# Gate rows by products with spread weights in the first stage, and a tail with split heads and maxima

## The diff under test

In the first stage the gate weights are spread on VectorE over 16 blocks of 128 x 128 with zeros between, so that products with the turned tokens as the moving operand accumulate the gate rows straight in PSUM, 128 x 128 for half of the pairs; the ScalarE copies and the second transposes go. The chain of gates runs twice, once for each half of the pairs, the first time among the normalisations. GpSimd's first four roots move ahead of or between its masks, its constants move back, and the spread gates of pairs 2 to 7 are all made ahead of the loop. The queries of pairs 2 to 7 are made by ScalarE. The decay products of pair p + 2 come after the scaling of pair p. The conversions for later stages move between the first two decay products.

In the tail, the heads of the last pair are issued in two halves, one ahead of the second turn of probabilities; most of the maximum is taken earlier, the last parts from the untransposed tokens. The maximum over the partitions goes by a TensorE transpose, a VectorE maximum of one row and a product with ones. GpSimd runs one unused all-reduce in the meantime, and its second one stays.

```diff
-        lstm_t = work[:, 3072:3328]
-        lstm_ig, lstm_z, lstm_e, lstm_lf, lstm_cs, lstm_g, lstm_G, lstm_m = (
-            work[0:64, 3328 + PT * k:3328 + PT * k + PT] for k in range(8))
+        gate_rows = work[:, 6400:8480]
...
-            stats(0)
-            stats(1)
-            v.wait_ge(ident_made, 1)
-            fold = small[0:64, 0:32]
-            v.tensor_tensor(fold, ident[0:64, 0:32], ident[0:64, 32:64], ALU.add)
-            v.tensor_tensor(qmask[:], quarter[:, 0:2], quarter[:, 2:4], ALU.add)
-            v.drain()
-            v.reduce_sum(tsel[0:64, :], fold.rearrange("p (t h) -> p t h", h=4), AX)
-            v.reduce_sum(hsel[0:64, :], fold.rearrange("p (t h) -> p h t", h=4), AX)
-            v.drain()
-            v.tensor_scalar(neg_hsel[0:64, :], hsel[0:64, :], -1.0, None, ALU.mult)
-            v.drain().then_inc(selectors_made, 1)
-            stats(2)
-            v.wait_ge(weights_in[0], 16)
-            gw = w("gates").rearrange("p (k n) -> p k n", k=3)
-            v.tensor_tensor(gw[:, 1, :], gw[:, 1, :], gw[:, 2, :], ALU.add).then_inc(gates_merged, 1)
+            def gates_spread():
+
+                v.wait_ge(weights_in[0], 16)
+                gw = w("gates").rearrange("p (k a h) -> p k a h", k=3, h=4)
+                for k in range(2):
+                    own = gate_rows[:, 1024 * k:1024 * k + 1056].rearrange("p (t x) -> p t x", x=132)[:, :, 0:P] \
+                        .rearrange("p t (a x) -> p t a x", x=32)[:, :, :, 0:4]
+                    part = gw[:, k:k + 1, :, :].to_broadcast([P, 8, 4, 4])
+                    if k == 0:
+                        v.tensor_copy(own, part)
+                    else:
+                        v.tensor_tensor(own, part, gw[:, 2:3, :, :].to_broadcast([P, 8, 4, 4]), ALU.add) \
+                            .then_inc(gates_merged, 1)
...
+            def magnitudes(f):
+                here = slice(P * f, P * f + P)
+                v.wait_ge(rows_taken, f + 1)
+                v.scalar_tensor_tensor(out=lstm_e[:, here], in0=lstm_z[:, here], scalar=-1.0, in1=lstm_z[:, here],
+                                       op0=ALU.mult, op1=ALU.max).then_inc(abs_made, 1)
...
+            def scans(f):
+                here = slice(P * f, P * f + P)
+                z, e, lf, cs_, ig, sg, sG = (t[:, here] for t in (lstm_z, lstm_e, lstm_lf, lstm_cs, lstm_ig, lstm_g,
+                                                                  lstm_G))
+                v.wait_ge(ln_made, f + 1)
+                v.scalar_tensor_tensor(out=lf, in0=z, scalar=0.0, in1=e, op0=ALU.min, op1=ALU.subtract)
+                v.drain()
+                v.tensor_tensor_scan(cs_, restart[0:64, here], lf, 0.0, ALU.mult, ALU.add)
+                v.tensor_tensor(ig, ig, lf, ALU.add)
+                v.drain()
+                v.tensor_tensor(sg, ig, cs_, ALU.subtract).then_inc(g_made, 1)
+                v.drain()
+                v.tensor_tensor_scan(sG, restart_neg[0:64, here], sg, -NEG, ALU.add, ALU.max)
+                v.drain()
+                v.tensor_tensor(lstm_rhs[32:64, f, :, :, :],
+                                lstm_G[32:64, here].rearrange("p (b q) -> p b q", b=2)[:, :, None, :]
+                                .to_broadcast([32, 2, 4, S]),
+                                neg_hsel[32:64, None, :, None].to_broadcast([32, 2, 4, S]), ALU.mult) \
+                    .then_inc(rhs_made, 1)
+                v.tensor_tensor(lstm_m[0:32, here], lstm_cs[0:32, here], lstm_G[0:32, here], ALU.add) \
+                    .then_inc(m_made, 1)
...
+            for c in range(4):
+                stats(c)
             apply(0)
             apply(1)
-            stats(3)
-            for p in range(2, PAIRS):
-                apply(p)
-            v.scalar_tensor_tensor(out=lstm_center.rearrange("p (h e) -> p h e", h=4),
-                                   in0=quarter[:, :, None].to_broadcast([P, 4, 32]), scalar=-1.0 / 32,
-                                   in1=ident[:].rearrange("p (h e) -> p h e", h=4), op0=ALU.mult, op1=ALU.add) \
-                .then_inc(center_made, 1)
-            v.wait_ge(rest_in, 96)
-            v.tensor_scalar(lstm_ow.rearrange("p (u d) -> p u d", u=2), row("out_w"), 1.0, None, ALU.add) \
-                .then_inc(ow_made, 1)
-            v.wait_ge(consts_made, 1)
-            v.reduce_sum(headmask8[:], headmask[:].rearrange("p (g j) -> p j g", j=8), AX)
-            v.tensor_copy(lensf[:], lens_i)
-            v.tensor_copy(ternw[:], tern_i)
-            v.drain()
-            v.tensor_scalar(ternw[:], ternw[:], -1.0, None, ALU.add)
-            v.tensor_scalar(neg_mask[:], mask_u8, -NEG, None, ALU.mult)
-            v.tensor_tensor(neg_len[:].rearrange("p (b k) -> p b k", k=S),
-                            iseq[:, None, :].to_broadcast([P, B, S]),
-                            lensf[:, :, None].to_broadcast([P, B, S]), ALU.is_ge)
+            gates_spread()
+            apply(2)
+            apply(3)
+            selectors()
+            apply(4)
+            apply(5)
+            magnitudes(0)
+            apply(6)
+            scans(0)
+            apply(7)
+            magnitudes(1)
+            scans(1)
+
+        def gates_taken_by(act, f):
+
+            here = slice(P * f, P * f + P)
+            act.wait_ge(gates_filled, f + 1)
+            act.activation(lstm_z[:, here], gates_banks[f][64:P, 0:P], ACT.Identity, bias=w("gate_bias")[64:P, 1:2])
+            act.activation(lstm_ig[:, here], gates_banks[f][0:64, 0:P], ACT.Identity, bias=w("gate_bias")[0:64, 0:1]) \
+                .then_inc(rows_taken, 1)
+
+        def logarithms_by(act, f):
...
-                        bk = gates_banks[f][:, 0:P].rearrange("p (g d t h) -> p g d t h", g=2, d=2, t=8)
-                        ins = pe.matmul(bk[:, :, :, t, :],
+                        ins = pe.matmul(gates_banks[f][:, 0:P], gate_rows[:, 1024 * k + P * t:1024 * k + P * t + P],
                                         (ctxT_all if k else xT_all)[:, PT * p + P * u:PT * p + P * u + P],
-                                        gw[:, k, :, :, :], start=(k == 0), stop=(k == 1))
+                                        start=(t == 0 and k == 0), stop=(t == 7 and k == 1))
...
-            def gates_turned(f):
-
-                pe.wait_ge(gates_taken, f + 1)
-                for k in range(2):
-                    ins = pe.transpose(rows_bank[:, PT * k + P * f:PT * k + P * f + P],
-                                       lstm_t[:, P * f + 64 * k:P * f + 64 * k + 64], ident[:])
-                ins.then_inc(rows_filled, 1)
...
-            pe.wait_ge(m_made, 1)
-            for f in range(2):
-                ins = pe.transpose(em_bank[:, 32 * f:32 * f + 32], lstm_m[0:32, P * f:P * f + P], ident[0:32, 0:32])
-            ins.then_inc(em_filled, 1)
             for p in range(PAIRS):
+                if p in (0, 2):
+                    f = p // 2
+                    pe.wait_ge(m_made, f + 1)
+                    pe.transpose(em_bank[:, 32 * f:32 * f + 32], lstm_m[0:32, P * f:P * f + P], ident[0:32, 0:32]) \
+                        .then_inc(em_filled, 1)
...
+            def queries(p):
+
+                act.wait_ge(xt_stored, p + 2)
+                act.wait_ge(inputs_used, p)
+                for h in range(2):
+                    act.activation(lstm_q[p % 2][:, h, :], cols(xT_all, p), ACT.Copy, scale=qmask[:, h:h + 1])
+                act.drain().then_inc(staged, 1)
...
+                if p + 2 < PAIRS:
+                    queries(p + 2)
...
+            def converts():
+
+                v.wait_ge(rest_in, 96)
+                v.tensor_scalar(lstm_ow.rearrange("p (u d) -> p u d", u=2), row("out_w"), 1.0, None, ALU.add) \
+                    .then_inc(ow_made, 1)
+                v.tensor_copy(lensf[:], lens_i)
+                v.tensor_copy(ternw[:], tern_i)
+                v.drain()
+                v.tensor_scalar(ternw[:], ternw[:], -1.0, None, ALU.add)
+                v.wait_ge(consts_made, 1)
+                v.reduce_sum(headmask8[:], headmask[:].rearrange("p (g j) -> p j g", j=8), AX)
+                v.tensor_tensor(neg_len[:].rearrange("p (b k) -> p b k", k=S),
+                                iseq[:, None, :].to_broadcast([P, B, S]),
+                                lensf[:, :, None].to_broadcast([P, B, S]), ALU.is_ge)
+
             decayed(0)
+            converts()
+            decayed(1)
             for p in range(PAIRS):
                 v.drain()
-                if p + 1 < PAIRS:
-                    decayed(p + 1)
                 sums(p)
                 if p >= 1:
                     residual(p - 1)
-                elif p == 0:
+                else:
                     masks()
                 scale(p)
+                if p + 2 < PAIRS:
+                    decayed(p + 2)
+                elif p + 2 == PAIRS:
+                    v.tensor_scalar(neg_mask[:], mask_u8, -NEG, None, ALU.mult)
...
+            for p in range(2, PAIRS):
+                spread(p)
```

(91 more changed lines are left out.)

84 lines of the change are left out of this document (39 added, 45 removed).

## The program it belongs to

```python
# first block, q = layernorm(x), k = v = ctx, 4 heads of 32
ig = einsum('bsf,hf->bsh', [q, k, v], igate_w) + igate_b;  fg likewise
log_fg = log_sigmoid(fg);  cs = cumsum(log_fg)
log_D = where(ltr, cs - shifted(cs).T, -inf) + ig.T
D = exp(log_D - max(log_D));  C = (q @ k.T / sqrt(32)) * D
h = C / (max(|sum(C)|, exp(-max(log_D))) + 1e-8) @ v     # then normalised by head, scaled by 1 + out_w
x = x + h
...
# last feed-forward: both inputs are rounded to 16 bits with one scale for the whole tensor
x_sim = quantize_a16(layernorm(x))        # scale = 32767 / max(|.|) over all 2048 x 128
hidden = gelu(x_sim @ W_in_sim + b_in)
out = quantize_a16(hidden) @ W_out_sim + b_out
```

## Baseline

| what | value |
|---|---|
| median of 3 runs | 1141.75 us (1138.97 to 1147.09) |
| the profiled execution | 1144.12 us, span 1142.4 us |
| PE, DVE, ACT, POOL busy | 88%, 69%, 48%, 21% |
| gate products and transposes on PE (L544, L564, L554) | 14.23 to 32.50 us |
| two gate products (L544) | every 0.43 us: 15.36, 15.80, 16.23 |
| first POOL operation after the memsets (L2747), the first transpose (L564) | starts at 10.15, at 14.23 |
| one pair of the loop in the first stage (start of L845 to start of L845) | 62.88, 69.31, 75.75 us |
| comparison for neg_len (L518), DVE | 2.28 us, starts at 26.60 |
| last attention heads (L2299) to the first scale of the last block (L2506) | 1085.53 to 1101.10 us |
| maximum over the last 256 tokens (L2553), DVE | 0.41 us |
| up products of the last feed-forward (L2490), PE | 14.20 us from 1103.79 |
| granted TensorE clock: 14.0 to 31.5, 49 to 72, 72 to 96, 1089 to 1104, 1104 to 1126 us | 1.00, 0.78, 0.64, 0.67, 1.00 |

### Its profile

The page is one execution under the profiler, slowest core; times in us unless marked ns, Lnnn a source line. Parts: engine busy times, 40 slices in busy tenths (PEclk is TensorE's granted clock), DMA queues, the critical chain, the costliest instruction groups (busy, mean ns, idle before and its releaser), DMA issues.

```text
span 1142.4 us, 33229 instructions
## 1 busy us (share of the span) xinstructions
PE 1004.6 (88%) x12392; PEld 805.7 (71%) x12392; DVE 788.7 (69%) x1883; ACT 549.8 (48%) x1051; POOL 240.6 (21%) x253
## 2 busy tenths in 40 slices
PE   5688999988999997899989999988999988878778
PEld 4457888865777775678867877766778776555536
DVE  6476776566777777455487677657776678887767
ACT  1224444553666553434355656545556553444533
POOL 4474222121233220323010000000000012234300
PEclk9968999998999998899999999999999999999979
DMA  9300000000000000000000000000000000000001
GB/s 368 133 2 1 0 0 0 1 1 3 1 0 0 0 0 1 1 1 0 1 2 1 0 0 0 2 2 2 0 0 0 1 1 1 1 1 0 1 1 37
DMA packets 5924, 16.20 MB, mean 14 GB/s; under 512 B 729, under 2 KB 4962, under 8 KB 5218
## 3 DMA queue, kind: packets, MB, share of 16 engines
q1 hardware_dynamic: 5858, 15.29, 3.4%
HBM read 14.24 MB, written 1.05 MB: 13 GB/s over the span
## 4 chain that ended last, share of the span: by engine, by line
PE 56%; DVE 15%; issue 13%; DVEq 9%; POOL 3%; ACT 3%; POOLq 1%; ACTq 0%
PE banks L1742 8%; PE banks L1815 5%; PE banks L1787 5%; PE banks L1449 4%; PE banks L917 3%; PE banks L1144 3%; PE banks L1775 3%; PE banks L1492 2%; PE banks L1803 2%; PE banks L1364 2%; PE banks L1566 2%; DVE xn L341 1%; PE banks L1479 1%; POOL small L845 1%; PE banks L1532 1%
## 5 line engine op out<-in xcount | busy, mean ns | idle before, releaser
L1750 ACT ACTIVATE work<-banks 128x512 f32<-128x512 f32 x128 | 74.9, 600 | 70.6 <-PE banks L1742 70.6
L363 POOL TENSOR_TENSOR rstd<-var,nhalf 128x2 f32<-128x2 f32 x64 | 45.0, 703 | 297.5 <-DVE var L334 289.8
L1345 ACT ACTIVATE work<-work 128x1024 f32<-128x1024 f32 x64 | 67.9, 1061 | 45.5 <-DVEq L1341 28.1
L1742 PE MATMUL banks<-xT_all,weights 128*128 (+1 forms) x384 | 86.2, 380 | 2.3 <-ACT work L1864 1.8
L1898 DVE TENSOR_TENSOR work<-banks,neg_mask 128x512 f32<-128x512 f32 x64 | 40.7, 685 | 62.4 <-PE banks L1775 60.8
L1742 PEld LDWEIGHTS banks<-xT_all,weights 128*128 128x128 f32 x384 | 71.5, 190 | 13.7 <-ACT work L1864 2.6
L955 ACT ACTIVATE work<-banks,weights 128x256 f32<-128x256 f32 x128 | 53.7, 473 | 55.8 <-PE banks L907 54.9
L1371 ACT ACTIVATE work<-banks 128x512 f32<-128x512 f32 x128 | 67.7, 604 | 13.9 <-PE banks L1364 7.9
L1815 PEld LDWEIGHTS banks<-weights,work 128*128 128x128 f32 x512 | 58.4, 191 | 14.8 <-ACT work L1864 14.8
L917 PE MATMUL banks<-weights,work 128*128 128x128 f32 x512 | 63.1, 276 | 4.8 <-DVE work L1035 4.4
L917 PEld LDWEIGHTS banks<-weights,work 128*128 128x128 f32 x512 | 60.9, 191 | 9.0 <-ACT work L955 7.6
(11 more groups left out here) (341 smaller groups left out, 2301.4 us busy)
## 6 DMA issues: line engine op xcount, KB each, us to landing
weights<-wpack SPq DMA_DIRECT2D x1, 5381.5 KB, 31.4
weights<-wpack SPq DMA_DIRECT2D x1, 2060.0 KB, 12.4
weights<-wpack SPq DMA_DIRECT2D x1, 2049.0 KB, 16.8
weights<-wpack SPq DMA_DIRECT2D x1, 1160.5 KB, 19.1
x_all<-x_in SPq DMA_DIRECT2D x2, 512.0 KB, 4.8
ctxT_all<-ctxT_in SPq DMA_DIRECT2D x1, 1024.0 KB, 6.2
out<-x_all SPq DMA_DIRECT2D x8, 128.0 KB, 1.8
rows<-rows_in SPq DMA_DIRECT2D x1, 832.0 KB
```

Source lines behind the costliest of these rows:

```text
L1345: act.activation(sm[:, u, :], sm[:, u, :], ACT.Exp, scale=scale).then_inc(h["exp"].sem, 1)
L1742: ins = pe.matmul(bank(ring.bank(f"qk{c}"))[:, j * PT:(j + 1) * PT], wt[:, 2 * (c % 4) + j, :], cols(src, p), start=True, stop=True)
L1750: act.activation(dst.rearrange("p c t -> p (c t)"), bank(ring.bank(f"qk{c}")), ACT.Copy) \
```

## A guess before measuring

Three short stretches were taken to be bound by chains of small instructions. Savings of 5 us (front), 5.5 (loop) and 3 (tail) summed to 13.5, giving 1128 us, range 1118 to 1137.

## Timing with the edit

Change in run time: -1.3%.

The changed kernel takes 1128.94 us (median of 4 runs, 1125.87 to 1131.57) against 1142.6 us for the kernel before (1138.97 to 1147.09): a ratio of 0.987, 95% interval 0.9846 to 0.9894, 13.7 us less. The profiled execution has a span of 1127.3 us against 1142.4.

A forecast was written before the change was run, and what follows sets the result against it.

The forecast's parts named there:

- Front: Gates to first exponents: first half's chain hidden among normalisations saves 6 us, earlier transposes 1, about 2 given back; net 5.
- exponents can follow the last gate product by about 2 us: End of the gates: with the first half's chain hidden among the normalisations, exponents start sooner, 6 us saved.
- TensorE's first transposes: Start of the kernel: transposes begin when the identity is there, ahead of the selectors, worth about 1 us.
- VectorE's new order: Before the loop: scans between two normalisations and the 2.28 us comparison after the first decay product give back about 2 us.
- The price of a gate product: Gates: old product takes about 0.21 us, set by weight load, so streaming 128 columns hardly adds TensorE time.
- Loop: Pairs: queries on ScalarE give 1.0 us, decay products stand under the root; 0.8 us net for each of 7, 5.5.
- Tail: Last block: earlier heads save 0.8 us, a shorter maximum 1.5, fewer steps before the all-reduce about 1; together 3.3.
- One unused product fewer: Tail: one warming product fewer on TensorE perhaps loses 0.5 us of the 3.3 saved there.
- Should stay as it was: Everything outside the three short stretches was to stay unchanged.
- The way to slower: Pair stays 6.4 us at half clock, VectorE's inserted work eats front's gain, last products lose 5 us: 1147 us.

## Review

### Why the prediction was right

The forecast was 1128 us; measured were 1128.94 and, run again, 1128.2. The main cause is the first stage, with shorter turns of its loop over pairs and earlier exponents: the expert stage behind it started its down products at 88.03 us instead of 98.47, 10.4 us earlier, where the forecast's two terms, front 5 and loop 5.5, had 10.5. The tail gave 4.0 us where 3.3 was forecast, and the products behind it lost 1.4 of them. But the two terms of the first stage were each off and made up for one another, and the stage's end wanders by 3 us between kernels with the same code, so that the hit to within 1 us is luck.

- **Front (forecast 5).** The step "exponents can follow the last gate product by about 2 us" held: they began 1.2 us after the last gate product (30.60), at 31.84 instead of 39.20 us, 7.4 earlier, and GpSimd's first power of the loop (the -0.5 that a pair waits for) came 6.8 earlier (43.29 for 50.13). TensorE's first transposes came 1.5 us earlier, forecast 1. The term seems mis-sized by the 2 us that VectorE's new order was to give back, of which only 0.6 show between exponents and power. But in the six kernels with the new first stage that power came between 42.36 and 44.67, and in the other kernel with the old one at 48.49, so the lead is anything from 3.8 to 7.8 us, and 5 lies in it. It could have been more: TensorE stood idle 3.67 us behind the scans (prefix sums and running maximum of the first half) that VectorE does ahead of the last normalisation, and with the scans moved behind it the exponents started at 26.45 and the stage ended 2.9 us earlier.
- **The price of a gate product** was misread. The old kernel issues two instructions for each, 0.21 us apart, so it cost 0.43 us, up to the last one at 30.90; the spread product first cost the same and from 18.2 to 23.1 us 0.22. That TensorE's time would hardly grow was right for a wrong reason.
- **Loop (forecast 0.8 us for each of 7 pairs).** The mechanism was right: VectorE's normalisation and GpSimd's queries hold each other up. With the queries alone put back on GpSimd a pair went from 5.17 to 6.00 us, and the normalisation from 0.61 to as much as 1.43. With the order of the decay products alone undone it was 5.66. The pair gained 1.27 us, more than forecast; the count was wrong. Of the seven periods between powers only three gained that much, and from the first power to the last only 3.7 us were gained (42.77 to 39.04). The last two pairs had no queries before either (5.65 and 5.07 us) and took 5.72 and 6.19 after. The 6.19 come from the change's place for neg_mask, a mask of 1.23 us that VectorE makes for a later stage: ahead of a normalisation, where it also stretched GpSimd's product for the pair from 0.72 to 1.77. With neg_mask taken out of the loop, the last pair took 5.13 or 5.14 in three kernels.
- **What the loop's term left out** is TensorE's clock. A pair of the kernel before took 6.43 or 6.44 us whether the granted clock was 0.50 or 0.93, so its length did not hang on TensorE. In the new order VectorE's decay products stand ahead of the normalisation and wait for TensorE: a pair took 5.17 us at a granted clock of 1.00, but 6.47 to 6.68 at 0.50 in four of the kernels tried, where the old order took 5.94 in the one such period there is. So the gain of the order seems to turn into a loss at the low level. In the second period of the changed kernel (6.21 us at 0.50) VectorE's sums waited 0.84 us behind products of TensorE, and in the sixth (5.72) its decay products waited 0.55.
- **Tail (forecast 3.3).** From the last exponentials to the reciprocal of the scale the profiles show 19.18 and 15.22 us, 4.0 less; with the tail alone changed it was 15.55. The reciprocal behind the heads came 1.5 us closer (7.04 to 5.51 us after the exponentials' start), forecast 0.8. That is as much as the clock makes alone: the 64 products of the heads took 3.61 us at a granted clock of 0.50 before, where those of the pair ahead took 2.05 at 1.00, and the two halves after ran at 1.00. That splitting them saved anything beyond that is not shown. From the normalised last pair to the scale it took 3.0 us less (6.08 to 3.04), forecast 2.5. Not foreseen: VectorE's bias addition now stands beside GpSimd's last root, which took 1.33 us for 0.69, 0.6 given back.
- **One unused product fewer (forecast: 0.5 lost).** These products only keep TensorE's clock up ahead of the last feed-forward. From the reciprocal of the first scale to the second maximum it took 19.59 us for 18.18, but a kernel with the new first stage and the old tail, three unused products and all, had 19.55. So the count of the products does not explain it. The granted clock in the first 4.2 us of the up products differs: 1.00 before, 0.59 in that kernel, 0.77 after the change. Without the two unused products left there the stretch took 20.43.
- **The rest of the kernel.** "Should stay as it was" holds for its code, not for its time: the lead over the kernel before is 10.4 us at the end of the first stage, 9.9 at 266 us and 12.6 at 1053. These 12.6, with 4.0 from the tail and 1.4 lost behind it, are the 15.1 us by which the profiled executions differ. With the first stage alone changed the lead shrank from 9.9 to 6.7 us in the same stages, and the median gave 7.1 us (ratio 0.9925, 0.9897 to 0.9952); the tail alone gave 1.4 (0.999, 0.9969 to 1.001). Why the halves do not add up to 13.7 was not settled. The end of the first stage itself lay between 87.2 and 90.3 us in six kernels that share its code. The forecast's error of 1 us is smaller than that.
- **The way to slower** did not happen as a whole, but its first step did in part: it said that TensorE at half clock would keep a pair at 6.4 us, and one period of the changed kernel took 6.21; in another kernel with the same loop three in a row took 6.60 to 6.68, and its first stage ended at 90.29 us. The front's gain was not eaten, and the products of the last block lost 1.4 us, not 5.

### What to carry to other kernels

Cost a VectorE operation on two SBUF tensors beside a GpSimd operation as nearly one after the other (0.61 and 1.04 us took 1.44 together); move one of them to ScalarE, or put between them a VectorE operation that reads PSUM. Such an operation waits for TensorE, though: read what a turn of the loop takes at the low clock level as well, since here the new order gained 0.5 us a turn at one level and took 0.5 us or more longer than the old one at the other. Count for how many turns of a loop a saving really holds: the last turns often lack the work that was taken away. The conversions moved into an idle stretch of VectorE gained nothing here, since they pushed back what came behind them, and a gain of 4 us early in a kernel of 1130 us did not show in the median, so read it from the stage.

### What the runs showed of the hardware

- Contention of VectorE and GpSimd is seen in both directions: a 0.61 us normalisation took 1.43 beside a 1.04 us query product, and GpSimd's weighting 1.77 instead of 0.72 beside VectorE's 1.23 us neg_mask. The Trainium skill, "SBUF — State Buffer", section "Who interferes with whom", says that a VectorE instruction with two SBUF inputs contends with a GpSimd instruction that reads SBUF, and one with at most one SBUF input, outside VectorE's two-port modes, does not. The normalisation (two inputs in SBUF) and the decay products (one input in PSUM, 0.76 us beside the weighting, 0.73 to 0.76 elsewhere) agree. The neg_mask has one SBUF input; whether it ran in such a mode no run here shows.
- GpSimd's first operation after its memsets starts at 10.15 us when it is the select that makes the identity and at 10.36 when it is a power, though the power's input was there at about 6.7. GpSimd stood idle 6.2 us before the first all-reduce of the kernel before (at 585 us) and 5.7 us before the first of its tail, 2.5 us of that behind the request; after a wait of 23.12 us the same all-reduce began 0.13 us behind its request. The Trainium skill, "GPSIMD Engine Reference", section "2.1 Instruction dispatch", gives about 6 us for the first call to a freshly loaded kernel; 6.2 and 5.7 us lie near it, but no run shows that they are that cost. The 8.8 us of idle time at the start of the program are longer.
- The granted clock reads 1.00 from 12.7 to 22 us, yet the same gate product took 0.43 us until 17.9 and 0.22 from 18.2 on, in one stretch without idle time. In the kernel before, the transposes took 0.63 to 0.67 us to the end of the gates, at a granted clock of 1.00 from 14 to 31.5 us; the same transposes took 0.38 in the kernel after at 19 and 20 us. So in this stretch the reading alone does not tell what a product costs. After TensorE's idle 3.67 us the granted clock was 0.50 and the product took 0.43 again. The timeline of the kernel after:

```profile
16.23 0.64 PE L592 MATMUL banks<-xT_all,work 128*128 128x128 f32 x2
16.66 0.63 PE L592 MATMUL banks<-ctxT_all,work 128*128 128x128 f32 x2
...
18.16 0.39 PE L592 MATMUL banks<-xT_all,work 128*128 128x128 f32 x2
18.39 0.39 PE L592 MATMUL banks<-ctxT_all,work 128*128 128x128 f32 x2
```

The starts are 0.43 us apart in the upper two rows and 0.23 in the lower two.
